# Four-layer sequence kernel: attention scores from operand rows in two halves of the partitions, 49 rows a head, instead of one head in all 128

**Profile.** How to read it: one execution, slowest core, us unless ns; L and a number is a source line. 1 busy time by engine, 2 the same in 40 slices (tenths; PEclk the granted TensorE clock), 3 DMA queues, 4 the chain that set the end, 5 groups by cost and what they waited for, 6 DMA issues and landing times. The chain is left out here.

```text
span 996.5 us, 14367 instructions; the slowest of 8 cores (988.3 to 996.5 us)
## 1 busy us (share of the span) xinstructions
PE 711.0 (71%) x4073; PEld 337.6 (34%) x4073; DVE 714.3 (72%) x1376; ACT 535.2 (54%) x676; POOL 294.0 (30%) x247
## 2 busy tenths in 40 slices
PE   1214177225667999999985893799999999566785
PEld 0111134112443533333223373452333321434464
DVE  3678874787986988888606568698888880787623
ACT  6783166125845477676771631456677668245332
POOL 0043244255754006000001747100470000155243
PEclk9657587556979999999996896799999999869798
DMA  8980400013026203000002201630200000040000
GB/s 263 336 261 1 149 0 1 2 23 114 1 70 149 43 1 44 1 2 1 1 1 60 79 1 69 153 51 1 44 2 1 2 1 1 1 138 25 14 1 11
DMA packets 18954, 52.70 MB, mean 53 GB/s; under 512 B 3248, under 2 KB 10813, under 8 KB 16446
## 3 DMA queue, kind: packets, MB, share of 16 engines
q1 hardware_dynamic: 18880, 51.80, 18.5%
HBM read 47.26 MB, written 4.47 MB: 52 GB/s over the span
## 5 line engine op out<-in xcount | busy, mean ns | idle before, releaser
L2691 DVE TENSOR_REDUCE arena<-ps 128x1 f32<-128x512 f32 x472 | 296.9, 684 | 43.6 <-PE ps L2602 42.2
L2764 ACT ACTIVATE arena<-ps 128x1024 f32<-128x1024 f32 x256 | 248.1, 1021 | 97.9 <-PE ps L2623 97.4
L2602 PE MATMUL ps<-arena 128*128 128x512 bf16 x512 | 171.0, 386 | 10.9 <-DMA arena<-qk 3.5
L2623 PE MATMUL ps<-arena 128*128 128x512 bf16 x512 | 150.4, 379 | 2.1 <-ACT arena L2764 2.1
L2637 PE MATMUL ps<-arena 128*32 128x512 f32 x1024 | 136.4, 604 | 1.7 <-ACT arena L2764 1.6
L1947 POOL TENSOR_TENSOR arena<-arena,neghalf 128x4 f32<-128x4 f32 (+1 forms) x12 | 16.0, 1336 | 264.2 <-DVE arena L1910 120.8
L2602 PEld LDWEIGHTS ps<-arena 128*128 128x128 bf16 x512 | 41.5, 98 | 145.4 <-issue 123.1
L2081 PE MATMUL ps<-arena,w 128*128 128x512 bf16 (+1 forms) x244 | 61.7, 417 | 17.2 <-DVE arena L2073 16.8
L2623 PEld LDWEIGHTS ps<-arena 128*128 128x128 bf16 x512 | 46.8, 97 | 65.3 <-issue 25.8
L1342 PE MATMUL ps<-ident,arena 128*128 128x128 f32 x108 | 20.3, 347 | 58.6 <-DVE arena L1238 20.0
L1724 PE MATMUL ps<-ident,arena 128*128 128x128 f32 x160 | 26.5, 320 | 37.7 <-ACT arena L1838 10.5
(11 more groups left out here) (381 smaller groups left out, 1237.7 us busy)
## 6 DMA issues: line engine op xcount, KB each, us to landing
arena<-in_ada_w SPq DMA_DIRECT2D x7, 1536.0 KB, 23.7
arena<-in_w SPq DMA_DIRECT2D x7, 1024.0 KB, 11.9
arena<-qk SPq DMA_DIRECT2D x48, 128.0 KB, 4.6
qk<-arena SPq DMA_DIRECT2D x16, 256.0 KB, 2.4
arena<-in_cond_w SPq DMA_DIRECT2D x1, 3584.0 KB, 12.4
arena<-in_w SPq DMA_DIRECT2D x3, 768.0 KB, 7.8
arena<-in_w SPq DMA_DIRECT2D x1, 2048.0 KB, 14.5
arena<-qk SPq DMA_DIRECT2D x32, 64.0 KB, 2.6
```

What stands on the lines that cost most here:

```text
L2602: return nc.tensor.matmul(m.ps[:, bank:bank + BANK], q_st[:, s, j, q * P:(q + 1) * P], k_st[:, s, j, half * BANK:(half + 1) * BANK], start ...
L2623: mm = nc.tensor.matmul(m.ps[:, bank:bank + BANK], k_st[:, s, j, t * P:(t + 1) * P], q_st[:, s, j, q * HALF:(q + 1) * HALF], start=True, s ...
L2691: nc.vector.tensor_reduce(maxes[:, h % 2, col, half:half + 1], m.ps[:, bank:bank + BANK], AX.X, ALU.max).then_inc(maxed.sem, 1)
L2764: nc.scalar.activation(prob[:, step % SLOTS, 2 * r:2 * r + 2, :].rearrange("p j n -> p (j n)"), m.ps[:, (2 + 2 * r) * BANK:(4 + 2 * r) * B ...
```

**Timings so far.**

- time, median of 3 runs: 999.59 us (999.3 to 1000.68)
- the profiled execution: time / span of its slowest core (core 3): 999.04 us / 996.5 us
- TensorE matmul / VectorE / ScalarE busy: 71% / 72% / 54% of the span
- mean granted TensorE clock, core 3: 0.861
- attention of the second layer, about: 312 to 512 us
- attention of the third layer, about: 650 to 840 us

**Reference program.**

```python
q, k, v = (qkv[:, :, i].transpose(0, 2, 1, 3) for i in range(3))      # 16 heads, hd = 16
attn = jax.nn.softmax(jnp.einsum('bhqd,bhkd->bhqk', q, k) * hd ** (-0.5), axis=-1)
o = jnp.einsum('bhqk,bhkd->bhqd', attn, v)
```

**Patch.** A stack now holds two heads of a group above each other: even heads have their rows in partitions 0 to 63, odd heads in 64 to 127. Each has three 16-row pieces (high x high, high x low, low x high; low x low is left out) and the row of the maximum: 49 rows. The key-major matmul reads those 49 rows, the query-major one 48. Units are taken in an order in which even and odd heads alternate. A stack is loaded by 12 transfers of two heads instead of 8 of four heads. The constants of the maximum's row are set in two memsets instead of three, and the row is no longer cleared when a stack is used again.

```diff
...
 PMAX = 8
 ROW_LOADS = 16 * (B + 1)
 STACKS = 3
-STACK_WORDS = STACKS * HG * L
+STACK_WORDS = STACKS * HG // 2 * L
 
 ARENA = 33600
 RAW_AT = ARENA - WL_COLS
...
             write_pair(0, 0)
             write_pair(0, 1)
             sp.wait_ge(*qk_out[0].upto(32))
+            sp.wait_ge(*stacks.preset.upto(2))
             stacks.load_first_keys(sp, 0)
             write_pair(1, 0)
             stacks.load_first_queries(sp, 0)
...
             rows_in=ROW_LOADS, film_in=16 * B)
 
 
-SHIFT = 4 * HD
+SHIFT = 3 * HD
+HALF_ROWS = P // 2
+LOADS = 12
 
 TWO_ONES = float(np.array([0x3F803F80], np.uint32).view(np.float32)[0])
 AHEAD = TB // CT * (B - 1)
...
     def __init__(self, m, S, io):
         a = Arena(m.arena)
         a.at = 2 * T * D
-        at = a.at
-        self.q, self.k = a.bf16(STACKS, HG, L), a.bf16(STACKS, HG, L)
-        self.below = [m.arena[:, at + i * STACK_WORDS // 2:at + (i + 1) * STACK_WORDS // 2] for i in range(2)]
+        self.q, self.k = a.bf16(STACKS, HG // 2, L), a.bf16(STACKS, HG // 2, L)
+        self.key_words = m.arena[:, 2 * T * D + STACK_WORDS // 2:2 * T * D + STACK_WORDS]
         self.arrived = S(*(f"stack_in{i}" for i in range(STACKS)))
         self.preset, self.first_in = S("preset", "first_in")
         self.io = io
...
     def load(self, sp, i):
 
         b, hg, _ = place(2 * i)
-        s = i % STACKS
-        for st, blk, order in ((self.q, 0, (0, 0, 1, 1)), (self.k, 2, (0, 1, 0, 1))):
-            for r, half in enumerate(order):
-                src = self.io["qk"][half, blk + hg // 2, 64 * (hg % 2):64 * (hg % 2) + 64, b * L:(b + 1) * L]
-                sp.dma_start(st[r * HD:(r + 1) * HD, s, :, :],
-                             src.rearrange("(j p) n -> p j n", p=HD)).then_inc(self.arrived[s].sem, 16)
+        cols = slice(b * L, (b + 1) * L)
+        self._queries(sp, i % STACKS, hg, slice(0, L), cols, self.arrived[i % STACKS])
+        self._keys(sp, i % STACKS, hg, slice(0, L), cols, self.arrived[i % STACKS])
 
     def load_first_keys(self, sp, c):
 
-        self._load_chunk(sp, self.k, 2, (0, 1, 0, 1), c, self.first_in)
+        cols = slice(c * HALF, (c + 1) * HALF)
+        self._keys(sp, 0, place(0)[1], cols, cols, self.first_in)
 
     def load_first_queries(self, sp, c):
-        self._load_chunk(sp, self.q, 0, (0, 0, 1, 1), c, self.arrived[0] if c else self.first_in)
-
-    def _load_chunk(self, sp, st, blk, order, c, arrived):
-        _, hg, _ = place(0)
-        rows, cols = slice(64 * (hg % 2), 64 * (hg % 2) + 64), slice(c * HALF, (c + 1) * HALF)
-        for r, half in enumerate(order):
-            src = self.io["qk"][half, blk + hg // 2, rows, cols]
-            sp.dma_start(st[r * HD:(r + 1) * HD, 0, :, cols], src.rearrange("(j p) n -> p j n", p=HD)).then_inc(arrived.sem, 16)
+        cols = slice(c * HALF, (c + 1) * HALF)
+        self._queries(sp, 0, place(0)[1], cols, cols, self.arrived[0] if c else self.first_in)
+
+    def _rows(self, half, blk, hg, odd, cols):
+
+        rows = self.io["qk"][half, blk + hg // 2, 64 * (hg % 2):64 * (hg % 2) + 64, cols]
+        return rows.rearrange("(j two p) n -> two p j n", two=2, p=HD)[odd]
+
+    def _queries(self, sp, s, hg, to, cols, arrived):
+        for odd in range(2):
+            for r, half in enumerate((0, 0, 1)):
+                at = HALF_ROWS * odd + r * HD
+                sp.dma_start(self.q[at:at + HD, s, :, to], self._rows(half, 0, hg, odd, cols)).then_inc(arrived.sem, 16)
+
+    def _keys(self, sp, s, hg, to, cols, arrived):
+        for odd in range(2):
+            for r, half in enumerate((0, 1, 0)):
+                at = HALF_ROWS * odd + r * HD
+                sp.dma_start(self.k[at:at + HD, s, :, to], self._rows(half, 2, hg, odd, cols)).then_inc(arrived.sem, 16)
 
     def clear(self, pool):
 
-        pool.memset(self.below[1][SHIFT:P, :], 0.0).then_inc(self.preset.sem, 1)
-        pool.wait_ge(*self.preset.upto(1))
-        pool.memset(self.below[1][SHIFT:SHIFT + 1, :], TWO_ONES).then_inc(self.preset.sem, 1)
-        pool.memset(self.below[0][SHIFT:P, :], 0.0).then_inc(self.preset.sem, 1)
+        for odd in range(2):
+            pool.memset(self.key_words[HALF_ROWS * odd + 32:HALF_ROWS * (odd + 1), :], TWO_ONES).then_inc(self.preset.sem, 1)
 
 
 def attention(nc, m, S, io, layer):
...
 
     s_mm, maxed, neg_ready, max_turned, max_read = S("s_mm", "maxed", "neg_ready", "max_turned", "max_read")
     row_in = S(*(f"row_in{i}" for i in range(2)))
-    st_mm, exped, pv_mm, ot_ready, o_turned, normed, v_copied, ones_set, row_cleared = S(
-        "st_mm", "exped", "pv_mm", "ot_ready", "o_turned", "normed", "v_copied", "ones_set", "row_cleared")
+    st_mm, exped, pv_mm, ot_ready, o_turned, normed, v_copied, ones_set = S(
+        "st_mm", "exped", "pv_mm", "ot_ready", "o_turned", "normed", "v_copied", "ones_set")
     w_high, = S("w_high")
     pair_mm, pair_read, qk_out1 = S("pair_mm", "pair_read", "qk_out1")
     folded = S(*(f"folded{i}" for i in range(len(FOLD_BATCHES))))
     high_pieces = [(name, WL[name][0] + at, BANK) for name in LATER for at in range(0, WL[name][1], BANK)] if layer == 1 else []
     later_in = dict(zip(LATER, S(*(f"next_in_{n}" for n in LATER))))
     stacks = Stacks(m, S, io)
-    stack_in, preset, q_st, k_st = stacks.arrived, stacks.preset, stacks.q, stacks.k
+    stack_in, q_st, k_st = stacks.arrived, stacks.q, stacks.k
     a = Arena(m.arena)
     v = a.f32(T, D)
     o_rows = a.f32(T, D)
...
         if u < FIRST_UNITS:
             return 0, FOLDED + u // 2, u % 2
         h, n = divmod(u - FIRST_UNITS, UNITS)
-        return h + 1, n // 2, n % 2
+        two, half, odd = n // 4, n // 2 % 2, n % 2
+        return h + 1, (2 * (two // TQ) + odd) * TQ + two % TQ, half
 
     def last_of(h):
         return FIRST_UNITS + h * UNITS
...
 
     def rows_of(h):
 
-        return 16 * (HG * (h // 2) + 1 if h % 2 == 0 else HG * (h // 2 + 1))
+        return 16 * (HG * (h // 2) + 2 if h % 2 == 0 else HG * (h // 2 + 1))
+
+    def loaded(s, n):
+
+        return 16 * (LOADS * n - (0 if s else LOADS // 2))
+
+    def shift_row(j):
+
+        return slice(HALF_ROWS * (j % 2) + SHIFT, HALF_ROWS * (j % 2) + SHIFT + 1)
+
 
     RING = (0, 1, 7)
     PV_BANK = 6 * BANK
...
 
                 sp.wait_ge(*max_read.upto(h + 1))
                 if h == 0:
-                    sp.dma_start(q_st[SHIFT:SHIFT + 1, 0, :, 0:HALF], first_max_t[0:HG, :]).then_inc(row_in[0].sem, 16)
+                    for odd in range(2):
+                        sp.dma_start(q_st[shift_row(odd), 0, :, 0:HALF], first_max_t[odd:HG:2, :]).then_inc(row_in[0].sem, 16)
                 for j in range(HG if h else 0):
-                    sp.dma_start(q_st[SHIFT:SHIFT + 1, s, j, q * HALF:(q + 1) * HALF],
+                    sp.dma_start(q_st[shift_row(j), s, j // 2, q * HALF:(q + 1) * HALF],
                                  max_t[j * TQ:(j + 1) * TQ, q, :]).then_inc(row_in[q].sem, 16)
 
             stacks.load_first_queries(sp, 1)
...
                     if t < TB - 1:
                         m.pool_chain.mark(ins)
                 ins.then_inc(v_copied.sem, 1)
-
-                nxt = i + 2
-                if STACKS <= nxt < NG:
-                    pool.wait_ge(*v_copied.upto(i + 1))
-                    pool.wait_ge(*st_mm.upto(4 * TB * (nxt - STACKS + 1)))
-                    pool.memset(q_st[SHIFT:SHIFT + 1, nxt % STACKS, :, :], 0.0).then_inc(row_cleared.sem, 1)
-                    pool.wait_ge(*row_cleared.upto(nxt - STACKS + 1))
 
         @block.tensor
         def _(pe):
...
                 h, col, half = unit_at(x[1])
                 i = h // 2
                 if h == 1 and x[1] == last_of(0):
-                    pe.wait_ge(*stack_in[0].upto(64))
+                    pe.wait_ge(*stack_in[0].upto(16 * LOADS // 2))
                 if h and h % 2 == 0 and x[1] == last_of(h - 1):
-                    pe.wait_ge(*stack_in[i % STACKS].upto(128 * (i // STACKS + 1) - (64 if i % STACKS == 0 else 0)))
-                    if i >= STACKS:
-                        pe.wait_ge(*row_cleared.upto(i - STACKS + 1))
+                    pe.wait_ge(*stack_in[i % STACKS].upto(loaded(i % STACKS, i // STACKS + 1)))
                 row_scores(h, col, half, bank).then_inc(s_mm.sem, 1)
 
             def row_scores(h, col, half, bank):
                 s, j, q = h // 2 % STACKS, col // TQ, TQ * (h % 2) + col % TQ
-                return nc.tensor.matmul(m.ps[:, bank:bank + BANK], q_st[:, s, j, q * P:(q + 1) * P],
-                                        k_st[:, s, j, half * BANK:(half + 1) * BANK], start=True, stop=True)
+                rows = slice(HALF_ROWS * (j % 2), HALF_ROWS * (j % 2) + SHIFT)
+                return nc.tensor.matmul(m.ps[:, bank:bank + BANK], q_st[rows, s, j // 2, q * P:(q + 1) * P],
+                                        k_st[rows, s, j // 2, half * BANK:(half + 1) * BANK], start=True, stop=True)
 
             def folded_pair(col):
 
...
```

(14 more changed lines are left out.)

**Predicted.** TensorE was taken to bind before the change and VectorE after it, in the attention steps. The terms: 999.6 - 25 (steps) - 2 (ends) + 2 (transfers) = 975 us; predicted 976 us, range 963 to 995.

**Effect.** The kernel now needs 1.7% less time.

| | before | after |
|---|---|---|
| time, median | 999.44 us (998.32 to 1000.68, 4 runs) | 982.35 us (980.75 to 983.66, 4 runs) |
| span of core 3 in the profiled execution | 996.5 us | 979.0 us |
| TensorE / VectorE / ScalarE / GpSimd busy | 711.0 / 714.3 / 535.2 / 294.0 us | 676.0 / 706.4 / 533.9 / 266.8 us |

The ratio is 0.9828, 95% interval 0.9807 to 0.9849: 17.1 us faster, a gain of just under 2%, clear of the noise.

The account below looks back on a forecast made before the run.

Parts of the forecast that it names:

- a gain of 25 us from overlapping products: In the attention steps: upper-half and lower-half products run together, 0.23 us a step over 108 steps, 25 us gained.
- 2 us at the ends of the attentions: At the end of a layer: ScalarE's first exponential of a step comes earlier, about 1 us gained in each layer.
- a loss of 2 us for more transfers: Loading the first stack: six transfers for each piece instead of four, 1 us allowed in each layer for later issues.
- VectorE bind with 2.53 us: In a step after the change: VectorE binds with 2.53 us, 2.63 with waits; TensorE needs about 2.3.
- The rival that was named: In the steps: halves do not overlap, a height change drains TensorE once each, 19 us; 1021 us with transfers; slower 0.10.

**Why the prediction was right or wrong.**

The forecast was 976 us, with 963 to 995; 982.35 us were measured. It counted on a gain of 25 us from overlapping products and of 2 us at the ends of the attentions, and on a loss of 2 us for more transfers. A "unit" below is a query-major score product, whose row maxima VectorE takes; a "key product" is a key-major one, which the exponential reads; a "value product" multiplies the exponentials with v; a step has about four units, four key products and eight value products.

**The overlap, expected, right in kind.** The main cause of the gain is that products of an even and an odd head, in the two halves of TensorE's rows, run at the same time. With every score product put back on all 128 rows, two memsets added for the rows that this brings in, and order and loads left as in the changed kernel, the steps with units took 156.9 and 156.8 us in the two layers, as before the change (156.9 and 156.9), against 148.6 and 148.4 us with the halves; that kernel took 1.0011 times the time of before, where the change took 0.9828.

**The size of that term, 25 us, was too large: 16.8 us.** The forecast took a step from 2.86 to 2.63 us, 0.23 us less, 108 times. The usual step did go from 2.83 to 2.63 us, but only about half of the steps take that. In each stretch of eight (core 3, by the starts of the exponentials), the third and the sixth step, where the small transposes come in, take 3.57 and 3.20 us (before 3.27 and 2.99), and the steps behind them 2.29 and 2.28 (before 2.85 and 2.83): a stretch of eight went from 23.25 to 21.9 us, 0.17 us a step. And 2.63 us was reached for another reason than the one given. The forecast let VectorE bind with 2.53 us and added 0.1 us of waits. In fact no engine is full: in 120 us TensorE is busy for 110.4 and VectorE for 112.65. In the timeline a loop sets such a step: a row maximum (0.69 us) frees one of the three PSUM banks that the units go through, 0.15 us later the unit that waited for it starts, 0.30 us later the value products behind it, 1.00 us later the next units, 0.49 us later the next maximum: 2.63 us. With the values moved ahead of one unit the loop took in a pair of key products; a step that shows it took 2.85 us. The steps of that kernel are uneven, so how much of its loss the loop explains stays open: a stretch of eight went from 21.9 to 24.1 us, and the kernel took 1.0168 times the time of before.

**The openings, priced with 2 us for the later transfers, cost 13.1 us.** This is the step that failed most. The transfers are part of it: the first unit comes 1.8 and 1.5 us later. The larger part, which the forecast did not have, lies in the opening of each attention (first unit to first exponential), where units of 48 rows run without the value products of the steps. There TensorE's granted clock was 1.2 GHz for 17.5 and 18.8 us instead of 0 and 4.7 us, and the openings took 5.3 and 4.5 us more. In the kernel before with nothing changed but its units, on 64 instead of 128 rows, the clock did the same for 16.6 and 18.8 us, and the openings took 5.9 and 4.9 us more; with 128 rows in the changed kernel it fell for 5.2 and 4.4 us alone, and they were 2.8 and 3.4 us shorter. So fewer rows lengthened the spell at half clock, and in the second layer of the kernel before, where the clock had not fallen at all, the 64-row units brought a fall. They are not needed for the fall itself: in the changed kernel the clock of core 3 fell 0.1 and 4.6 us ahead of the first unit, where TensorE waits for 4.30 and 4.96 us for the transfers. Some 0.8 us of each opening, by an estimate from the spacing of four units among 128-row transposes, is the cost of changing the height. In the steps, where pairs of halves and 128-row value products alternate, the clock was 2.4 GHz but for 0.9 and 0.4 us; why, no run shows.

**The memsets were taken for work beside the path; they gave 11.5 us.** Before the third layer's attention, the change replaces three GpSimd memsets of 5.2 us each by two of 2.65 us, and so it does before the second's. The forecast left them out, since nothing waits for them. But ahead of the third layer's attention VectorE has a tensor_scalar of four elements a partition, which was held for 10.39 us until GpSimd's last memset ended, and which takes 0.23 us after. With two long memsets added again in unused memory, for which no other engine waits, the kernel went from 0.9828 to 0.9966 of the time of before, 13.7 us; 12.6 us of it lie in that place.

**The end of an attention**, forecast with 2 us in both layers together for the earlier exponential, gave 1.0 us.

**The rival that was named** (no overlap, and TensorE drains once a step at a change of height, 1021 us) did not come, but its mechanism exists: with 64-row units between 128-row key products a step grew by 0.41 us over four such changes. The changed kernel keeps its units and keys in halves of the same height, and so has no such change among them; from a unit to the value products it takes 0.30 us, and it took 0.31 us before.

So the nearness of 976 to 982 us owes something to chance: 8.2 us too much were booked for the steps and 1.0 us for the ends, 11.1 us too little for the openings, and a gain of 11.5 us was missed. (That leaves 2.4 us: 1.4 for rounding the sum of 974.6 up to 976, and about 1 us of gain outside these stages.)

**What to carry to other kernels.**

Price a change of layout by everything that it resizes, not by the products alone: here the smaller memsets on an engine that nothing waited for gave two thirds of what the overlap gave. Look for instructions of VectorE that are far longer than others with the same operands; they count as busy, and no wait of VectorE's own shows them, though engines that wait for VectorE do. Where products get fewer rows, look at each stage in which they run alone, since the clock may fall there, and keep neighbours at the same height.

**What the runs showed of the hardware.**

- The granted clock stayed at half through stretches in which TensorE was busy all the time: 10.00 of 10 us at 0.50 with units on 64 rows. In the same 10 us of the kernel with these units on 128 rows TensorE was busy for 8.97 us, and the clock was 1.00.
- The fall itself did not need such products: in the changed kernel TensorE of core 3 was busy for 0.00 of the 3.9 us ahead of one fall. With all products on 128 rows the half clock then lasted 6.8 us there, with 48 rows 20.5 us.
- A change between a product of 64 and one of 128 rows cost about 0.1 us, 42.4 us over the steps of both layers; with the longer openings that kernel took 58 us more.
- Products in different halves of the rows began 3 to 83 ns apart, and a pair spanned 0.38 to 0.46 us instead of 0.59 us.
- GpSimd's memset of a single partition (1 x 6144) took 5.21 us, as long as one of 64 partitions (5.22 us), and VectorE's tensor_scalar was held through both. VectorE's scalar_tensor_tensor with an operand in PSUM was not held by the same memsets ahead of the second layer's attention: 0.75 us each, with and without them.
